# Seven buffers for weight pieces, a residual summed in place, and two gate and up chunks made ternary in the last attention rounds of a block with a ternary FFN on eight cores

**Profiler page.** One profiled execution on the slowest core, in us unless ns is written; L12 is line 12 of the kernel. 1 busy time (PEld: TensorE's weight loads), 2 busy tenths in 40 slices (PEclk: granted clock), 3 DMA queues, 4 the chain that ended last, 5 costly groups with the idle time before them and its releaser, 6 DMA issues.

```text
span 1408.3 us, 24968 instructions; the slowest of 8 cores (1387.4 to 1408.3 us)
## 1 busy us (share of the span) xinstructions
PE 1171.6 (83%) x9088; PEld 653.3 (46%) x9088; DVE 720.3 (51%) x1316; ACT 613.9 (44%) x961; POOL 150.1 (11%) x150
## 2 busy tenths in 40 slices
PE   0523588999999999824886999999999999999987
PEld 0212266776767667511333444444444444444443
DVE  4567566777878877624565333334333343333321
ACT  1647426776777776717785422122221122221300
POOL 1284000100101001000000000000000000000010
PEclk9755699999999999856799999999999999999999
DMA  9995514757566666539893011011110111100010
GB/s 211 218 227 176 169 55 156 255 182 238 199 191 214 211 211 223 175 106 317 252 297 125 1 38 38 1 38 38 38 38 5 34 38 38 38 31 1 31 60 30
DMA packets 54728, 174.14 MB, mean 124 GB/s; under 512 B 6352, under 2 KB 8656, under 8 KB 54608
## 3 DMA queue, kind: packets, MB, share of 16 engines
q1 hardware_dynamic: 43488, 145.28, 32.4%
q0 software_dynamic: 11120, 27.27, 8.0%
HBM read 162.03 MB, written 20.97 MB: 130 GB/s over the span
## 4 chain that ended last, share of the span: by engine, by line
PE 68%; DMA 9%; DVE 9%; ACT 6%; issue 6%; SPq 1%; DVEq 0%; ACTq 0%; POOLq 0%; POOL 0%; PEldq 0%; PEld 0%
PE psum L1516 14%; PE psum L1518 14%; PE psum L1529 8%; PE psum L1531 8%; PE psum L634 5%; DMA xb<-x_own 5%; PE psum L642 4%; PE psum L846 4%; ACT slab L1367 3%; DMA slab<-wu_l 2%; PE psum L689 2%; PE psum L1504 2%; PE psum L678 1%; PE psum L699 1%; DMA xb<-x_other 1%
## 5 line engine op out<-in xcount | busy, mean ns | idle before, releaser
L1516 PE MATMUL psum<-WG,XQ 128*128 128x512 fp8e4 x1024 | 396.4, 387 | 54.6 <-DVE WU L1411 53.1
L1518 PE MATMUL psum<-WU,XQ 128*128 128x512 fp8e4 x1024 | 396.2, 387 | 0.0
L1377 ACT ACTIVATE sg_sb<-psum,gsc 128x512 f32<-128x512 f32 x128 | 87.3, 683 | 450.0 <-PE psum L1516 450.0
L1529 PE MATMUL psum<-WD,xh 128*128 128x512 fp8e4 x512 | 197.3, 385 | 6.4 <-DVE yb L1464 6.4
L1531 PE MATMUL psum<-WD,xh 128*128 128x512 fp8e4 x512 | 197.4, 386 | 0.0
L1434 DVE SCALAR_TENSOR_TENSOR H<-psum,usc,sg_sb 128x512 f32<-128x512 f32 x128 | 95.9, 749 | 191.4 <-ACT sg_sb L1377 191.4
L1516 PEld LDWEIGHTS psum<-WG,XQ 128*128 128x128 bf16 x1024 | 101.6, 99 | 180.4 <-issue 67.3
L1518 PEld LDWEIGHTS psum<-WU,XQ 128*128 128x128 bf16 x1024 | 101.6, 99 | 121.5 <-issue 8.4
L634 PE MATMUL psum<-XN,Wqkv 128*128 128x128 bf16 x2112 | 133.4, 224 | 25.8 <-DVE lsf L1112 23.0
L1423 DVE TENSOR_SCALAR xh<-psum 128x1024 bf16<-128x1024 f16 x64 | 41.5, 687 | 218.7 <-PE psum L1504 218.6
L634 PEld LDWEIGHTS psum<-XN,Wqkv 128*128 128x128 bf16 x2112 | 124.8, 100 | 31.3 <-issue 31.0
(11 more groups left out here) (161 smaller groups left out, 1408.8 us busy)
## 6 DMA issues: line engine op xcount, KB each, us to landing
slabA<-wd_l SPq DMA_DIRECT2D x64, 512.0 KB, 6.2
slabA<-wg_l SPq DMA_DIRECT2D x32, 512.0 KB, 6.2
slabA<-wu_l SPq DMA_DIRECT2D x32, 512.0 KB, 6.6
slab<-wg_l SPq DMA_DIRECT2D x32, 512.0 KB, 6.9
slab<-wu_l SPq DMA_DIRECT2D x32, 512.0 KB, 6.5
xb<-x_own SPq DMA_DIRECT2D x16, 512.0 KB, 22.5
xb<-x_other SPq DMA_DIRECT2D x16, 512.0 KB, 7.9
xres<-x_own SPq DMA_DIRECT2D x16, 512.0 KB, 8.0
```

The source lines that it names most:

```text
L1516: gi = e.matmul(bg[:, :], XQ[:, t % 4, kk, :], WG[:, nt, kk, :], start=(kk == 0), stop=(kk == 7))
L1518: ui = e.matmul(bu[:, :], XQ[:, t % 4, kk, :], WU[:, nt, kk, :], start=(kk == 0), stop=(kk == 7))
L1529: e.matmul(pd[:, 0:512], xh[:, k % 2, kc, :], WD[:, kc, 0:512], start=(kc == 0), stop=(kc == 31))
```

**Starting point.**

| what | value |
|---|---|
| median of 3 runs | 1411.29 us (1407.11 to 1494.58) |
| the profiled execution | 1409.8 us, span of the slowest core 1408.3 us |
| spans of the eight cores in it | 1387.4 to 1408.3 us |
| TensorE busy (matmul) | 1171.6 us, 83% of the span |
| VectorE busy | 720.3 us, 51% |
| ScalarE busy | 613.9 us, 44% |
| GpSimd busy | 150.1 us, 11% |
| HBM traffic of the core | 162.03 MB read, 20.97 MB written |
| chain that ended last | PE 68%, DMA 9%, DVE 9%, ACT 6%, issue 6% |

**Task.**

```python
xn = _layernorm(x)
x = x + _L0_attn_ref(xn, ...) + _L0_ffn_ref(xn, w_gate, w_up, w_down)

# attention: 16 heads of 64, each row sees the 128 rows before it (itself included);
# 64 pooled latent rows per sequence are seen by 4 latent heads
local = _local_attention(heads(q), heads(k), heads(v))
remote = lat_out @ rout_w + rout_b
gate = sigmoid(local @ gl_w + remote_h @ gr_w)
out = (gate * local + (1 - gate) * remote_h) @ out_w + out_b

# FFN: hidden 1024, inner 4096
def _weight_quant(w):                      # ternary weights
    scale = 1.0 / clip(mean(abs(w)), 1e-5)
    return clip(round(w * scale), -1, 1) / scale
def _act_quant(x):                         # 8-bit activations, one scale per row
    scale = 127.0 / clip(max(abs(x), axis=-1), 1e-5)
    return clip(round(x * scale), -128, 127) / scale
def _bitlinear(x, w):
    return _act_quant(x) @ _weight_quant(w).T
ffn = _bitlinear(silu(_bitlinear(x, w_gate)) * _bitlinear(x, w_up), w_down)
```

**Modification.** Weight pieces get seven buffers instead of four: two come from the place of `obuf`, which goes away because the residual is now summed in `xres` and stored from there, and one is new. The order of the pieces in the rounds is new (`SPLIT` now gives pieces made ternary first, then pieces summed): rounds 0 to 13 take nine pieces, round 14 takes two, and rounds 15 and 16 take eight each. The last sixteen are the first two chunks of gate and up (`EARLY = 16`), which are rounded, clipped and put in their place ahead of the FFN stage. For that, the means of w_gate and w_up are made in round 14 (`GU_T`), in place of a step behind the last round. The load of `XQ`, the quantised rows of the first four tiles, moves from the start of the FFN stage to the end of the attention stage. TensorE no longer waits for the other engines between attention and FFN, and GpSimd no longer waits for its stores before it ends the attention stage; the loads of the FFN stage wait for them. In the FFN stage, ScalarE and VectorE now work on the pieces of chunk nt+2, behind the work of each tile of chunk nt.

```diff
-    obuf = NEXT("obuf", [128, 2, D], F32)
+    slabB = NEXT("slabB", [128, 2, 1024], F32)
...
+    slabC = NEXT("slabC", [128, 1024], F32)
...
-    SPLIT = [(8, 0)] * 6 + [(4, 4)] * 7 + [(8, 0), (4, 4), (8, 0)]
-    ABS0 = [sum(a for a, c in SPLIT[:t]) for t in range(NT + 1)]
-    CNV0 = [sum(c for a, c in SPLIT[:t]) for t in range(NT + 1)]
-    assert ABS0[NT] == 96 and CNV0[NT] == 32
+
+    SPLIT = ([(0, 9)] * 5 + [(4, 5)] * 6 + [(2, 7)] * 3 + [(2, 0)] +
+             [(8, 0)] * 2)
+    EARLY = 16
+    PIECE0 = [sum(a + c for c, a in SPLIT[:t]) for t in range(NT + 2)]
+    ABS0 = [sum(a for c, a in SPLIT[:t]) for t in range(NT + 2)]
+    CNV0 = [sum(c for c, a in SPLIT[:t]) for t in range(NT + 2)]
+    assert ABS0[NT - 1] == 96 and CNV0[NT + 1] == 32 + EARLY
+    DOWN_T = 4
+    GU_T = 14
+
+    NSL = 7
+
+    def piece_buf(p):
+        b = p % NSL
+        return (slabA[:, b, :] if b < 4 else slabB[:, b - 4, :] if b < 6
+                else slabC[:, :])
+
+    def piece_kind(t, k):
+
+        c = SPLIT[t][0]
+        return (False, CNV0[t] + k) if k < c else (True, ABS0[t] + k - c)
...
+    def gu_piece(idx):
+
+        nt, q = divmod(idx, 8)
+        return half_slab(1 + q // 4, 4 * nt + q % 4)
+
+    def gu_place(idx):
+        nt, q = divmod(idx, 8)
+        k0 = 2 * (q % 4)
+        return (WG, WU)[q // 4][:, nt, k0:k0 + 2, :]
...
     def sp_attn(e):
+        def pieces(t, k0, k1):
+            for k in range(k0, min(k1, sum(SPLIT[t]))):
+                p = PIECE0[t] + k
+                if p == 4:
+
+                    e.wait_ge(lkv_mm, 1)
+                if p >= NSL:
+
+                    u = max(u for u in range(NT + 1) if PIECE0[u] <= p - NSL)
+                    of_abs, n = piece_kind(u, p - NSL - PIECE0[u])
+                    if of_abs:
+                        e.wait_ge(abs_done, n + 1)
+                    elif n < 32:
+                        e.wait_ge(wd_clip, n + 1)
+                    else:
+                        e.wait_ge(slab_clip, n - 31)
+                of_abs, n = piece_kind(t, k)
+                if of_abs:
+                    src = half_slab(n // 32, n % 32)
+                elif n < 32:
+                    src = half_slab(0, n)
+                else:
+                    src = gu_piece(n - 32)
+                e.dma_start(out=piece_buf(p), in_=src
+                            ).then_inc(ab_in[p % NSL], 16)
+
         for t in range(NT):
+            pieces(t, 0, 4)
             if t >= 2:
-                e.wait_ge(o_evac, 2 * (t - 1))
+
+                e.wait_ge(o_out[t % 2], 16 * (t // 2))
             e.dma_start(out=xres[:, t % 2, :],
                         in_=x_own[128 * t:128 * t + 128, :]
                         ).then_inc(xr_in[t % 2], 16)
-            for p in range(8 * t, 8 * t + 8):
-                if p >= 4:
-
-                    u, k = divmod(p - 4, 8)
-                    if k < SPLIT[u][0]:
-                        e.wait_ge(abs_done, ABS0[u] + k + 1)
-                    else:
-                        e.wait_ge(wd_clip, CNV0[u] + k - SPLIT[u][0] + 1)
-                k = p - 8 * t
-                if k < SPLIT[t][0]:
-                    m, sl = divmod(ABS0[t] + k, 32)
-                else:
-                    m, sl = 0, CNV0[t] + k - SPLIT[t][0]
-                e.dma_start(out=slabA[:, p % 4, :], in_=half_slab(m, sl)
-                            ).then_inc(ab_in[p % 4], 16)
+            pieces(t, 4, 9)
+
+
+        e.wait_ge(rq_evac, NT + 2)
+        for t in range(4):
+            e.dma_start(out=XQ[:, t, :, :].rearrange("p a n -> p (a n)"),
+                        in_=xq_scr[t, :, :]).then_inc(xqf_in[t], 16)
+        pieces(NT, 0, 8)
...
-                if t == 5:
+
+                if t == DOWN_T:
                     e.wait_ge(abs_sum, 1)
                     e.matmul(pb[7][:, 288:289], onesf[:, :], stt[:, 0:1],
+                             start=True, stop=True)
+                if t == GU_T:
+                    e.wait_ge(abs_sum, 2)
+                    e.matmul(pb[7][:, 289:291], onesf[:, :], stt[:, 1:3],
                              start=True, stop=True)
                 for pair in range(2):
                     inst = e.matmul(pb[7][:, 272:288], lpT[:, pair, :],
                                     RVOg[:, pair, :], start=(pair == 0),
                                     stop=(pair == 1))
                 inst.then_inc(rq_mm, 1)
-
-        e.wait_ge(abs_sum, 2)
-        e.matmul(pb[4][:, 0:2], onesf[:, :], stt[:, 1:3],
-                 start=True, stop=True).then_inc(abs_tot, 1)
...
-            e.tensor_tensor(out=obuf[:, k % 2, sl], in0=pb[7 - half][:, :],
+            e.tensor_tensor(out=xres[:, k % 2, sl], in0=pb[7 - half][:, :],
...
-        def wd_clips(t, k0, k1):
-            for k in range(k0, min(k1, SPLIT[t][1])):
-                c = CNV0[t] + k
-                p = 8 * t + SPLIT[t][0] + k
-
-                e.wait_ge(rq_mm, c // 2 + 1)
-                e.wait_ge(wd_round, c + 1)
-                e.tensor_scalar(out=WD[:, c, :],
-                                in0=slab_ints(slabA[:, p % 4, :]),
-                                scalar1=1.0, scalar2=-1.0, op0=Alu.min,
-                                op1=Alu.max, saturate=False
-                                ).then_inc(wd_clip, 1)
+        def clips(t, k0, k1):
+            for k in range(k0, min(k1, SPLIT[t][0])):
+                n = CNV0[t] + k
+                p = PIECE0[t] + k
+                if n < 32:
+
+                    e.wait_ge(rq_mm, n // 2 + 1)
+                    e.wait_ge(wd_round, n + 1)
+                    dst = WD[:, n, :]
+                    ints = slab_ints(piece_buf(p))
+                else:
+
+                    e.wait_ge(v_mm, 2 * NT + 2)
+                    e.wait_ge(slab_round, n - 31)
+                    dst = gu_place(n - 32)
+                    ints = slab_ints(piece_buf(p)).rearrange(
+                        "p (a n) -> p a n", a=2)
+                e.tensor_scalar(out=dst, in0=ints, scalar1=1.0, scalar2=-1.0,
+                                op0=Alu.min, op1=Alu.max, saturate=False
+                                ).then_inc(wd_clip if n < 32 else slab_clip, 1)
...
+            if t == GU_T:
+                e.wait_ge(abs_done, 96)
+                e.reduce_sum(stt[:, 1:2], absS[:, 32:64], axis=AX.X)
+                e.reduce_sum(stt[:, 2:3], absS[:, 64:96],
                              axis=AX.X).then_inc(abs_sum, 1)
...
-                if k >= 2:
-                    e.wait_ge(o_out[k % 2], 16 * (k // 2))
+                clips(t, 0, 2)
                 o_copy(0, k)
                 o_copy(1, k)
...
-        e.wait_ge(abs_done, 96)
-        e.reduce_sum(stt[:, 1:2], absS[:, 32:64], axis=AX.X)
-        e.reduce_sum(stt[:, 2:3], absS[:, 64:96],
-                     axis=AX.X).then_inc(abs_sum, 1)
-        e.wait_ge(abs_tot, 1)
-        e.tensor_scalar(out=wsc[:, 4:6], in0=pb[4][:, 0:2],
-                        scalar1=1.0 / (D * INNER), scalar2=1e-5,
-                        op0=Alu.mult, op1=Alu.max).then_inc(gstep, 1)
-        gs += 1
-        e.wait_ge(gstep, gs)
-        e.reciprocal(out=wsc[:, 1:3], in_=wsc[:, 4:6])
...
+        def pieces(t, k0, k1):
+            for k in range(k0, min(k1, sum(SPLIT[t]))):
+                p = PIECE0[t] + k
+                buf = piece_buf(p)
+                of_abs, n = piece_kind(t, k)
...
-                        in_=obuf[:, k % 2, :]).then_inc(o_out[k % 2], 16)
-        e.wait_ge(o_out[0], 16 * 8)
-        e.wait_ge(o_out[1], 16 * 8)
...
     def sp_ffn(e):
+
+        e.wait_ge(o_out[0], 16 * 8)
+        e.wait_ge(o_out[1], 16 * 8)
         e.dma_start(out=outb[:, :], in_=outb_in[:, :]).then_inc(outb_ready, 16)
-        for t in range(4):
-            e.dma_start(out=XQ[:, t, :, :].rearrange("p a n -> p (a n)"),
-                        in_=xq_scr[t, :, :]).then_inc(xqf_in[t], 16)
-        for idx in range(64):
-
-            nt, q = divmod(idx, 8)
-            if idx >= 8:
+        for idx in range(EARLY, 64):
+            n = idx - EARLY
+            if n >= 8:
                 e.wait_ge(slab_clip, idx - 7)
-            e.dma_start(out=slab[:, idx % 8, :],
-                        in_=half_slab(1 + q // 4, 4 * nt + q % 4)
-                        ).then_inc(slab_in[idx % 8], 16)
+            e.dma_start(out=slab[:, n % 8, :],
+                        in_=gu_piece(idx)).then_inc(slab_in[n % 8], 16)
...
-        for idx in range(8):
-            round_slab(idx)
         for nt in range(8):
             for t in range(GRP):
-                if nt < 7:
+                silu(t, nt)
+                if nt < 6:
                     for q in range(8 * t // 3, 8 * (t + 1) // 3):
-                        round_slab(8 * nt + 8 + q)
-                silu(t, nt)
+                        round_slab(8 * nt + EARLY + q)
...
-        stage_start(e, 2)
         pe_ffn(e)
```

(107 more changed lines are left out.)

**Outcome.** The edit saved 2.6% of the run time.

| what | before | after |
|---|---|---|
| median of the timed runs | 1409.2 us (4 runs) | 1370.19 us (4 runs, 1369.05 to 1374.03) |
| ratio | | 0.9736, 95% interval 0.9701 to 0.977 |
| spans of the eight cores, profiled | 1387.4 to 1408.3 us | 1358.8 to 1372.5 us |
| ScalarE busy | 613.9 us | 614.1 us |
| HBM read, core | 162.03 MB | 162.03 MB |

The kernel became 39 us faster by the medians of all runs, 37 us by the ratio. The same work is done, with the same bytes; it is another place that it is done in. Before and after were timed in turn on one chip, so that the median of before is not quite that of the table ahead.

What follows compares the result with a forecast made beforehand. The prediction took TensorE to bound the attention rounds, then its wait for weights to about 770 us to set the end. Minus 31, minus 6 and plus 2 us gave minus 35 us: 1376 us, between 1362 and 1392 us.

Steps and rivals of the forecast that it cites:

- Sixteen pieces leave the stretch at 1.97 us each, minus 31 us: Between attention and FFN, where TensorE waits for weights: sixteen of 64 gate and up pieces leave, at 1.97 us each, minus 31 us.
- TensorE enters the FFN right behind the output projection and works while pieces come, priced at nothing: At the FFN's start: with chunks 0 and 1 ready, TensorE works while the next pieces come; no time of its own given.
- The last round no longer waits 6.76 us for a piece, so the FFN's loads start 6 us earlier, minus 6 us: Last attention round: seven buffers and the empty round 14 remove most of a 6.76 us wait; FFN loads start earlier, minus 6 us.
- A ninth piece in rounds 0 to 13, plus 2 us: Attention rounds 0 to 13: about 1.3 us more of ScalarE each, most in idle time, plus 2 us in all, estimated.
- the 2.5 us a round that would have undone the gain: Rounds 0 to 13: ninth piece ahead of the gate's exponential; 2.5 us growth per round would lose all 35 us, giving 1411 us.
- the forecast of minus 35 us: Whole kernel: the sum of the predicted gains and the predicted cost, minus 35 us, giving 1376 us.

**Why the prediction was right, and where it missed.**

The main cause of the outcome is that sixteen of the 64 gate and up pieces left the stretch in which TensorE waits for weights and went into the last attention rounds, where loads, ScalarE and VectorE had room. With no piece early the kernel took 1406.22 us (ratio 0.9955 to before); with sixteen early and the rest in the same order, 1377.51 us (0.9766). That is 27 us of the 37 by the ratios, 1.7 us a piece. The rest are about 6 us from the other parts of the change together and about 4 us from the new order in the FFN stage, the latter not clear of the noise.

- **Sixteen pieces leave the stretch at 1.97 us each, minus 31 us.** Right in mechanism and nearly in size. In one and the same order, first to last rounding fell from 118.4 us with no piece early to 85.8 us with sixteen, on the median core. That is 33 us, and 27 to 29 us of it reached the time: the first rounding of the stretch came at 631.6 us instead of 629.1. The 1.97 us were counted from 629.85 us as the first load, which is the issue of the fifth; from the first one at 627.38 us it is 2.01 us a piece. That the DMA engines are nearer to the limit than ScalarE was read rightly as well: with half of the rounding left out the stretch took 79.1 us and the kernel 1370.13 us, no clear gain, and with 20 of the 48 loads left out the stretch fell from 80.7 to 73.9 us with ScalarE busy 30.00 of 30 us, though the time of that one execution, 1371.18 us, didn't fall. Loads bind, with ScalarE 7 us behind: from 670 to 700 us the changed kernel moved 322 GB/s at a DMA share of 1.00. The Trainium skill, in "HBM Reference", section "Specifications (TRN2)", puts a core's share at about 358 GB/s when both cores of a pair stream. The 322 GB/s over 30 us stay below it. Over the 4 us from 675 to 679 us of the kernel with one early chunk the profile gives 393 GB/s, so it isn't shown to be what holds the loads here.
- **TensorE enters the FFN right behind the output projection and works while pieces come, priced at nothing.** It does: first gate and up matmul at 616.2 us instead of 643.9. Pricing it at nothing was right: with the wait for all engines put back, it started 8 us later and the ratio stayed (0.9738 against 0.9736).
- **The last round no longer waits 6.76 us for a piece, so the FFN's loads start 6 us earlier, minus 6 us.** This step failed. The wait did go, but round 16 now rounds eight pieces itself. They stand behind the last copies of `mixT` in ScalarE's queue: on the slowest core they run from 614.89 to 626.44 us, with waits for loads of only 0.24 and 0.44 us, and only then do all engines but TensorE leave the stage. The first load of the FFN is issued at 628.16 instead of 627.38 us, and the first rounding on the median core came 1.3 us later than before. Not even with rounds 15 and 16 empty did it come earlier than 629.1 us, because the attention rounds themselves end later (616.4 us instead of 612.9 there).
- **A ninth piece in rounds 0 to 13, plus 2 us.** The size was nearly right, the last output projection ends 3.0 us later, but the place was not the one named. From the latent exponential of round 0 to that of round 15 each core took 373.7 to 379.0 us before and 374.6 to 384.8 after. Twelve of the fifteen steps between are from 0.8 us shorter to 0.4 us longer than before, so the 2.5 us a round that would have undone the gain did not come: the ninth piece fell into idle time of ScalarE (busy 125.27 of 170 us after, 120.94 before). Three steps are longer on the median core: from round 7 to 8 (27.9 us instead of 25.4), from 13 to 14 (26.7 instead of 25.4) and from 14 to 15 (26.7 instead of 24.8).
- **Not in the prediction: the means of w_gate and w_up in round 14.** They account for the last two of these steps. VectorE has to wait for the last sum of round 13, 1.88 or 1.89 us on every core, before it may go on with the round, and TensorE then waits 2.92 to 3.07 us instead of 1.1. From about the end of that wait its clock is at the lower level for 3.4 or 6.8 us on seven of the eight cores, where it was at 1.00 before; the core whose clock stays up takes 25.6 us for the step from 14 to 15. The longer step from 13 to 14 is there in every changed kernel, also with no piece early. That is some 3 us, as much as the last output projection comes later. It is read from the traces; no run put the means back behind the last round. Before, then after:

```profile
556.65 1.95 PE L634 MATMUL psum<-XN,Wqkv 128*128 128x128 bf16 x32 [1.10 <-DVE lsf L1112]
...
555.16 0.18 DVE L1131 TENSOR_REDUCE stt<-absS 128x1 f32<-128x32 f32 x1 [1.88 <-ACT slabC L1267]
559.19 2.98 PE L683 MATMUL psum<-XN,Wqkv 128*128 128x128 bf16 x27 [2.92 <-DVE lsf L1178]
```

- **Not in the prediction: the new order.** Working the pieces of chunk nt+2 behind each tile, in place of those of chunk nt+1 ahead of it, keeps the DMA engines at 1.00 where the old order leaves 0.80. It took the stretch from 85.8 to 80.7 us and gave back 2 us behind the last rounding (20.2 us to the first transpose of H instead of 17.9).

So the forecast of minus 35 us stands beside 37 measured by the ratio, 39 by the medians, and a part of that closeness is luck: the pieces brought 27 us and not 31, the 6 us of an earlier start did not come, about 6 us came from the other parts in a way that the traces don't locate, and about 4 us from an order that was not priced.

**What to carry to other kernels.**

When one stretch is bound by loads and the one before it has idle loads and idle engines, move whole units of the work across the boundary, and price each by the measured time per unit in the stretch that it leaves (1.97 us there before, of which 1.7 us came back here), not by the engine time that it takes (1.42 us of ScalarE). Letting an engine in earlier is worth nothing when it then waits for the same last piece. And in queues that run in order, producer work put behind consumer work needs a lead of a full unit more: with two chunks in hand the order paid about 4 us, with one it made the kernel slower than it had been. A step that needs all pieces of a kind, as a mean does, makes the round it is put into wait for the last of them, so its place has a price too (some 3 us here).

**What the runs showed of the hardware.**

The cost of a short wait of TensorE is more than the wait. With one chunk early, each wait of 6.62 us was followed by about 5 us in which a gate and up pair of matmuls took 0.85 us instead of 0.43, the lower level of the clock, 1.2 GHz, instead of 2.4; the mean granted clock of that kernel was 0.922 on its slowest core against 0.937 with the whole change. A wait of 2.92 to 3.07 us in round 14 of the changed kernel was followed by the lower level as well, on seven of eight cores, while the waits of 1.1 us in the rounds ahead of it in the kernel before left its slowest core's granted clock at 1.00 up to 580 us. In the kernel with one chunk early ScalarE stood idle for 7.26 us in front of a silu, and the two roundings behind it then followed at once, with no wait for their loads. The Trainium skill, in "Perfetto Trace Analysis", section "Tensor Engine Instruction (MATMUL, LD_WEIGHTS)", says that ScalarE and VectorE are strict first-in-first-out; the timeline agrees.

Also unexpected: from 376 to 381 us, at the step from round 7 to 8, the changed kernel has on its slowest core a gap on TensorE that the profile puts to no engine ("issue"), 2.6 us of it ahead of one group of matmuls, just where the loads are full:

```profile
376.00:381.00 5.00, 3.27 (x31) 3.28 (x32) 1.50 (x2) 4.09 (x6) 0.00 (x0) 0.67 1.01 320
```

Before, this step takes 25.4 to 25.6 us on every core. In the changed kernel it takes 25.0 to 29.5 us, by core. In the kernels with other edits, whose code is the same in this round, the median core lies between 25.2 us (old order in the FFN stage) and 28.3 us (one chunk early), so it comes and goes from one execution to the next. What holds TensorE there was not tested.
